# Attended outputs stored in another order, and the first measurement tile prepared inside the interaction stage

**Profile.** One profiled execution on the slowest core, in us unless ns is written; L12 is line 12 of the kernel. 1 busy time (PEld: TensorE's weight loads), 2 busy tenths in 40 slices (PEclk: granted clock), 3 DMA queues, 4 the chain that ended last, 5 costly groups with the idle time before them and its releaser, 6 DMA issues. The chain is left out here.

```text
span 1593.2 us, 27986 instructions
## 1 busy us (share of the span) xinstructions
PE 1388.6 (87%) x10097; PEld 1283.7 (81%) x10097; DVE 1058.1 (66%) x1904; ACT 887.5 (56%) x1530; POOL 268.0 (17%) x195
## 2 busy tenths in 40 slices
PE   6899979989989989993479998999788984699997
PEld 5899879989989989993479887988677863587885
DVE  5600158898888889885233355687687875869873
ACT  3422357677767766763233255676575765656534
POOL 2400023224222422241211211121111100000000
PEclk9999999999999999997789999999898987799999
DMA  7233311141132132212777788889996957544401
GB/s 225 88 119 116 112 62 53 66 152 72 53 132 105 53 132 106 105 53 86 142 97 178 128 157 211 192 179 252 216 281 146 254 210 264 193 160 150 148 1 53
DMA packets 93460, 219.11 MB, mean 138 GB/s; under 512 B 8081, under 2 KB 47313, under 8 KB 91217
## 3 DMA queue, kind: packets, MB, share of 16 engines
q1 hardware_dynamic: 58576, 184.67, 32.0%
q0 software_dynamic: 34816, 33.56, 17.0%
HBM read 133.27 MB, written 84.93 MB: 137 GB/s over the span
## 5 line engine op out<-in xcount | busy, mean ns | idle before, releaser
L67 PE MATMUL bank<-hT_hi,fold_hi 128*128 x768 | 220.8, 287 | 8.8 <-DVE fold_lo L873 5.5
L68 PE MATMUL bank<-hT_lo,fold_hi 128*128 x768 | 218.0, 284 | 0.0
L69 PE MATMUL bank<-hT_hi,fold_lo 128*128 x768 | 218.0, 284 | 0.0
L67 PE MATMUL bank<-out_hi,woT_then_measT 128*128 128x256 f32 x512 | 152.2, 297 | 35.8 <-DMA out_lo<-attended 32.9
L67 PE MATMUL bank<-intT_hi,attn_hi 128*128 128x512 f32 x384 | 152.8, 398 | 18.0 <-issue 10.1
L67 PEld LDWEIGHTS bank<-hT_hi,fold_hi 128*128 128x128 f32 x768 | 148.0, 193 | 12.8 <-issue 6.1
L68 PE MATMUL bank<-intT_lo,attn_hi 128*128 128x512 f32 x384 | 152.1, 396 | 0.0
L69 PE MATMUL bank<-intT_hi,attn_lo 128*128 128x512 f32 x384 | 151.6, 395 | 0.0
L68 PEld LDWEIGHTS bank<-hT_lo,fold_hi 128*128 128x128 f32 x768 | 148.1, 193 | 0.0
L69 PEld LDWEIGHTS bank<-hT_hi,fold_lo 128*128 128x128 f32 x768 | 148.1, 193 | 0.0
L69 PE MATMUL bank<-out_hi,woT_then_measT 128*128 128x256 f32 x512 | 147.7, 288 | 0.0
(11 more groups left out here) (235 smaller groups left out, 3848.9 us busy)
## 6 DMA issues: line engine op xcount, KB each, us to landing
attended<-oT_split SPq DMA_DIRECT2D x17, 2048.0 KB, 6.4
carry<-states SPq DMA_DIRECT2D x36, 768.0 KB, 6.2
states<-z_out SPq DMA_DIRECT2D x32, 768.0 KB, 4.2
out_hi<-attended POOLq DMA_DIRECT2D x64, 256.0 KB, 6.3
out_lo<-attended POOLq DMA_DIRECT2D x64, 256.0 KB, 8.6
folded_weights<-fold_out SPq DMA_DIRECT2D x32, 384.0 KB, 2.3
carry<-folded_weights SPq DMA_DIRECT2D x32, 384.0 KB, 4.4
cosines_of_pairs<-cosines SPq DMA_DIRECT2D x36, 256.0 KB, 2.1
```

The source lines that it names most:

```text
L67: nc.tensor.matmul(out, lh, rh, start=first, stop=False)
L68: nc.tensor.matmul(out, lh, rl, start=False, stop=False)
L69: return nc.tensor.matmul(out, ll, rh, start=False, stop=last)
```

**Starting point.**

| | before |
|---|---|
| time, median of 3 (lowest to highest) | 1598.49 us (1595.85 to 1602.69) |
| profiled execution: its time, its span | 1594.95 us, 1593.2 us |
| TensorE busy, share of the span | 1388.6 us, 87% |
| VectorE busy | 1058.1 us, 66% |
| ScalarE busy | 887.5 us, 56% |
| DMA moved, packets | 219.11 MB, 93460 |
| packets under 2 KB | 47313 |

**Reference program.**

```python
# B=1024 tokens, N=4 states, D=512, H=8 heads of HD=64
sr, si = enc(real weights), enc(imaginary weights)            # (B, N, D)
q, k, v (r and i) = heads(s @ W.T + b)                        # (B, H, N, HD)
ar = qr kr + qi ki;  ai = qi kr - qr ki                       # over HD
w = softmax(sqrt(ar**2 + ai**2 + 1e-8) * HD**-0.5)
out_r, out_i = w @ vr, w @ vi                                 # attended outputs (B, N, D)
attn_r, attn_i = out_r @ Wo_r.T + bo_r, out_i @ Wo_i.T + bo_i
R = attn_r @ int_Wr - attn_i @ int_Wi                         # per state n
I = attn_r @ int_Wi + attn_i @ int_Wr
f = cos(arctan2(Ii Rj - Ri Ij, Ri Rj + Ii Ij)) * strength     # (B, N, N, D)
sup_r, sup_i = sum_j f R_j, sum_j f I_j, both / norm
mr = sup_r @ Mr.T - sup_i @ Mi.T;  mi = sup_r @ Mi.T + sup_i @ Mr.T
out = gelu(layernorm(sqrt(mr**2 + mi**2) @ post_W.T + post_b))
```

**Modification.** It has two parts. First, the attended outputs lie in DRAM by quarter, partition, state and half of the heads, with the chunks next to each other and both parts inside a chunk: a store writes eight runs of 2 KB a partition instead of one of 16 KB, and a load reads one run of 8 KB a partition, four loads a step instead of eight with runs of 1 KB. Second, the measurement weights are turned between the interaction stage's last two products, and tile 0's late cosine, its gains and its loads are done in the interaction stage too; tiles 6 and 7 leave one more pair to the measurement stage. The measurement stage begins with the last layer's weights alone, and does tile 1's late pairs and gains behind tile 0's superposition.

```diff
-        oT = sb("oT", [P, HC, N, TQ])
-        oT_ = sb("oT_split", [P, 2, HC, N, TQ], F32R)
+        oT = sb("oT", [P, N, HC, TQ])
+        oT_ = sb("oT_split", [P, N, HC, 2, TQ], F32R)
...
-            def store(it):
+            def store(it, q, c):
+
                 wait_apart(sp, s_split, it + 2)
-                sp.dma_start(f32(o_dram[bass.ds(it, 1)]).rearrange("a p s h n t -> (a p) (s h n t)"),
-                             f32(oT_[:]).rearrange("p s h n t -> p (s h n t)")).then_inc(s_out, 16)
+                to = o_dram[q] if isinstance(q, int) else o_dram[bass.ds(q, 1)].rearrange("a p j c w -> (a p) j c w")
+                sp.dma_start(f32(to[:, :, c] if isinstance(c, int) else to[:, :, bass.ds(c, 1)].rearrange("p j a w -> p (j a) w")),
+                             f32(oT_[:]).rearrange("p n h s t -> p (n h) (s t)")).then_inc(s_out, 16)
...
-    return j < N - 1 or i == 0 or (i == 1 and tile < TILES - 4)
+    return j < N - 1 or i < (2 if tile < TILES - 4 else 1 if tile < TILES - 2 else 0)
...
-        o_ = pair("out", [P, RI, KD, TQ])
+        o_ = sb("out_parts", [P, RI, KD, 2, TQ], F32R)
...
-                for x in range(2):
-                    for ri in range(RI):
-                        for hh in range(HC):
-                            src = o_view[q, :, ri * HD:(ri + 1) * HD, x, hh, n, :].rearrange("c p t -> p c t")
-                            pool.dma_start(o_[x][hh * HD:(hh + 1) * HD, ri], src).then_inc(s_oin, 16)
+                for ri in range(RI):
+                    for hh in range(HC):
+                        src = o_dram[q, ri * HD:(ri + 1) * HD, n * HC + hh, 1:KD + 1]
+                        pool.dma_start(o_[hh * HD:(hh + 1) * HD, ri].rearrange("p c s t -> p c (s t)"), src).then_inc(s_oin, 16)
...
+            def turn_meas(j):
+                ri, m = MJ[j]
+                if j == 0:
+                    pe.wait_ge(s_ahi0, n_a * STEPS)
+                    pe.wait_ge(s_meas, 16 * RI)
+                if j >= ZB:
+                    pe.wait_ge(s_tlo, turn_0(N) + j - ZB + 1)
+                for k in range(KD):
+                    mm = nc.tensor.transpose(banks[j % ZB][:, k * P:(k + 1) * P], rows[:, ri, m, k * P:(k + 1) * P], const.ident[:])
+                mm.then_inc(s_tf, 1)
+
-            def product(s):
+            def product(s, beside=()):
                 n, q = step_of(s)
-                pe.wait_ge(s_alo, 3 * (s + 1))
+                if s < STEPS - 1:
+                    pe.wait_ge(s_alo, 3 * (s + 1))
                 pe.wait_ge(s_tlo, turn_0(n + 1))
                 for t in range(TT):
 
                     at_least(pe, s_m, TT * (s - 1) + t + 1)
-                    for i in Z_ORDER:
+                    for nth, i in enumerate(Z_ORDER):
+                        if s == STEPS - 1:
+                            pe.wait_ge(s_alo, 3 * s + nth + 1)
...
+                        for j in beside[3 * t + nth:3 * t + nth + 1]:
+                            turn_meas(j)
...
-                    product(s - 1)
-            product(STEPS - 1)
+                    product(s - 1, range(4) if s == STEPS - 1 else ())
+            turn_meas(4)
+            turn_meas(5)
+            product(STEPS - 1, range(6, len(MJ)))
...
+            s = STEPS
+            meas_lo((3,))
+            for nth in range(3):
+                attn_lo(s - 1, nth)
+            state(s - 2, 1)
+            mag2(s - 2, 1)
+            meas_lo((4, 5))
+            cosines(s - 2, 0)
+            products(s - 2, 1, False)
+            first_late_mag2()
+            cosines(s - 2, 1)
+            first_late_dots()
+            first_late_cosine()
+            meas_lo((6, 7))
+            first_gains()
+            state(s - 1, 0)
+            products(s - 1, 0, True)
+            state(s - 1, 1)
+            mag2(s - 1, 1)
...
-            for j, (w, m) in enumerate(TJ):
-                ps = banks[TB + j % NTB]
-                at_least(pe, s_tlo, j - NTB + 1)
+            for m in range(KD):
                 for k in range(KD):
-                    mm = nc.tensor.transpose(ps[:, k * P:(k + 1) * P], w_rows[w][:, m, k * P:(k + 1) * P], const.ident[:])
+                    mm = nc.tensor.transpose(banks[TB + m][:, k * P:(k + 1) * P], shared.post_rows[:, m, k * P:(k + 1) * P], const.ident[:])
                 mm.then_inc(s_tf, 1)
-            pe.wait_ge(s_tlo, len(TJ))
             pe.wait_ge(s_const, 3)
             superpose(0)
             norm(0)
+            pe.wait_ge(s_tlo, KD)
             measure(0)
...
-            products(0)
-            dve.wait_ge(s_st, 16)
-            nc.vector.tensor_scalar(st_half[:], st[:], -0.5, None, ALU.mult).then_inc(s_half, 1)
-            turns_lo(range(3))
-            cosines(0)
-            turns_lo(range(3, len(TJ)))
-            gains(0)
             weight(0)
-            products(1)
-            cosines(1)
-            gains(1)
+            for m in range(KD):
+                post_lo(m)
             dve.wait_ge(s_vec, 16 * 3)
             for t in range(TILES):
                 supT_lo(t, 0)
                 supT_lo(t, 1)
+                if t == 0:
+                    products(1)
+                    cosines(1)
+                    gains(1)
+                    weight(1)
+                    products(2)
...
-    attended = nc.dram_tensor("attended", (KD * NQ + 1, P, 2, HC, N, TQ), F32R, kind="Internal").ap()
+    attended = nc.dram_tensor("attended", (NQ, P, N * HC, KD + 1, 2 * TQ), F32R, kind="Internal").ap()
```

More of the change, by code:

```diff
@@ L621, in _ @@
             with sp.Fori(0, KD - 1) as c:
-                with sp.Fori(0, NQ - 1) as q:
-                    store(c * NQ + q)
+                store(c * NQ, NQ - 1, c)
+                with sp.Fori(0, NQ - 2) as q:
+                    store(c * NQ + q + 1, q, c + 1)
                 load(c + 1, range(len(VJ)))
-                store(c * NQ + NQ - 1)
+                store(c * NQ + NQ - 1, NQ - 2, c + 1)
             sp.wait_ge(s_flo, (KD + 1) * len(VJ))
@@ L630, in _ @@
                 sp.dma_start(carry.wo_rows[:, ri], wo[ri].rearrange("(m p) d -> p m d", p=P)).then_inc(carry.s_wo, 16)
[L631 to L635, removed]
+            store((KD - 1) * NQ, NQ - 1, KD - 1)
+            with sp.Fori(0, NQ - 1) as q:
+                store((KD - 1) * NQ + q + 1, q, KD)
+            store(STEPS, NQ - 1, KD)
             sp.wait_ge(s_out, 16 * (STEPS + 2))
@@ L954, in __init__, with pair_of, stage_interact @@
         self.z0 = flat[:, 0:N * RI * D].rearrange("p (n r d) -> p n r d", n=N, r=RI)
[L955 to L960, removed]
+        self.gain0 = self.rows[:, 0]
+        self.post_rows = self.rows[:, 1]
+        self.cos = carry.buf[:, 0:len(PAIRS) * D].rearrange("p (c d) -> p c d", c=len(PAIRS))
+        self.st = sb("strengths", [P, TILES, N, N])
+        self.st_half = sb("strengths_minus_half", [P, TILES, N, N])
+        sem = lambda name: E(nc.semaphore(name))
+        self.s_st, self.s_half = sem("strength_in"), sem("strengths_scaled")
+        self.s_post, self.s_z0, self.s_cosin = sem("post_rows_in"), sem("first_z_in"), sem("cosines_in")
+        self.s_dot, self.s_p, self.s_x = sem("late_dot_products"), sem("late_mag2_products"), sem("late_dots")
+        self.s_inv, self.s_newt, self.s_c = sem("late_root_inverse_steps"), sem("late_newton_steps"), sem("late_cosines")
+        self.s_g0, self.s_g = sem("gains_begun"), sem("gains_step")
+LATE = [[p for p, (i, j) in enumerate(PAIRS) if not paired_early(i, j, t)] for t in range(TILES)]
+FIRST = (1, 0, 0, 0)
+NEXT = [(0, 2), (1, 2), (2, 1), (3, 1), (0, 3), (1, 3), (2, 3), (3, 2)]
+def pair_of(i, j):
+    return PAIRS.index((min(i, j), max(i, j)))
+def stage_interact(nc, const, carry, shared, banks, int_r, int_i, bo_cols, o_dram, z_dram, cos_dram, meas_r, meas_i, post_w, strength):
     with ExitStack() as ctx:
@@ L1003, in stage_interact @@
         BESIDE = [range(i * n_t // n_a, (i + 1) * n_t // n_a) for i in range(n_a)]
-        PARTS = (1, 2, 0)
         Z_ORDER = (0, 2, 1)
+        parts = lambda s: (1, 2, 0) if s < STEPS - 1 else Z_ORDER
+        MJ = [(ri, m) for ri in range(RI) for m in range(KD)]
         step_of = lambda s: (s // NQ, s % NQ)
@@ L1061, in store_cosines, with first_tile_old, first_tile_rest, first_tile_cosines @@
                     sp.dma_start(cos_dram[PAIRS.index((i, step_of(s)[0])), rows_of(s, k)], cos[:, b]).then_inc(s_cst[b], 16)
+            def first_tile_old():
+                sp.wait_ge(s_alo, 3 * (STEPS - 1))
+                sp.wait_ge(s_st[0], 16 * ((N - 2) * NQ + 1))
+                for n in range(N - 1):
+                    sp.dma_start(shared.z0[:, n], z_dram[n, 0:P, 0:RI, :]).then_inc(shared.s_z0, 16)
+            def first_tile_rest():
+                sp.wait_ge(s_c, done_last(1))
+                sp.wait_ge(s_st[0], 16 * ((N - 1) * NQ + 1))
+                for i, n in enumerate(PAIRS[-1]):
+                    sp.dma_start(dots[1][:, i], z_dram[n, 0:P, 2, :]).then_inc(s_mags0, 16)
+                sp.wait_ge(s_alo, 3 * STEPS)
```

(81 more changed lines are left out.)

187 lines of the change are left out of this document (109 added, 78 removed).

**Effect.** About level: a run takes 0.41% more time than it did.

| | before | after |
|---|---|---|
| time, median (lowest to highest), 20 runs each | 1596.3 us (1590.37 to 1605.11) | 1603.82 us (1599.01 to 1608.0) |
| ratio to before, 95% interval | | 1.0041 [1.0026, 1.0055] |
| span of the profiled execution | 1593.2 us | 1598.1 us |
| VectorE busy | 1058.1 us | 1057.3 us |
| DMA packets | 93460 | 78467 |

The kernel became slower by 0.4%: 6.5 us by the ratio, 7.5 by the medians; the two profiled executions differ by 4.9. The first view of after is who TensorE waited for in the whole execution (us in total, times, longest).

What follows compares the result with a forecast made beforehand. Between attention and measurement the kernel was taken as bound in turn by TensorE and the loads of attended outputs; 1598.5 - 34 (loads) - 15 (stage's end: 20 off, 5 back) gave about 1549 us, range 1526 to 1576 us.

Steps and rivals of the forecast that it cites:

- 34 us from the loads: Loads of attended outputs in the interaction stage: 14 us off the first two waits, 17 off others, a few more.
- 15 from the stage's end: Between the last interaction product and the first superposition: 20 us off the 41.7 us gap, 5 given back.
- The loads: runs of 8 KB bring them near the hardware queue's 362 GB/s: Loads of attended outputs: a step's 2 MB takes about 6 us of all engines instead of 17; four issues replace eight.
- 14 us off the two longest waits: TensorE's load waits in the first two steps: 14 of 25.5 us go; the rest stays for issue and landing.
- 17 off the others: TensorE's later waits for loads of attended outputs: 17 of the other 25 us go.
- The stores in runs of 2 KB cost nothing: Stores of attended outputs: 2 KB runs lie beside a step of attention and cost nothing.
- The stage will end no earlier, but 20 us come off the gap before the first superposition: Interaction stage's end: VectorE does some 20 us more before evacuating the last product; the gap after it loses 20 us.
- 5 us are given back, as tile 1's gains are not ready: Measurement stage: tile 1's gains are no longer ready when tile 0's measurement ends, which costs 5 us.
- The third late pair of tiles 6 and 7 lies beside TensorE: Measurement stage, tiles 6 and 7: one late pair more, done beside TensorE, with no cost in the sum.
- a slow case of about 1610 us: Strongest way to a slower end, about 1610 us: three conditions together; slower of any kind had chance 0.03.
- Two of its three conditions: Slow case: 8 KB loads as slow as small ones; 2 KB stores and VectorE's longer row before stage's end on path.

**Why the prediction was wrong.**

The forecast was about 1549 us, in a range of 1526 to 1576: 34 us from the loads, and 15 from the stage's end (20 gained, 5 given back). The kernel took 1603.82 us. Both terms failed, by about as much: the loads brought 8 us, 26 less than forecast, and the second part lost 13 where 15 were to be gained.

**The main cause of the measured outcome: the second part moved work to places where TensorE waits for it.** By itself, on the old order of the outputs, it took 1.0084 [1.0057, 1.011] of the time of before, and the new order alone 0.995 [0.9931, 0.9969]; together they took 1.0041 [1.0026, 1.0055]. VectorE is busy 1058.1 us before and 1057.3 after, so its work was moved and not removed. The 24.4 us between the measurement stage's start and the first superposition, which the change cut to 3.4, had not been idle for the other engines: VectorE was busy 19 of those 24 us, tile 1's loads landed in them, and tile 1's late pair and gains followed beside tile 0's superposition. After the change tile 0's share of this work lies ahead of the interaction stage's end, which takes 13.5 us longer from the last attention product on. Tile 1's share stands behind tile 0's superposition, and from there to the end the kernel takes 247.1 us instead of 226.9. With tile 1's late pair and gains left out that stretch took 232.9 us (up to some 4 us of this saving may be the last layer's vectors, which land earlier in that run), with the third late pair of tiles 6 and 7 left out 240.5, and with both left out and the measurement weights loaded one step earlier 224.8; this last kernel took 0.9855 [0.9834, 0.9875] of the time of before.

Point by point:

- *The loads: runs of 8 KB bring them near the hardware queue's 362 GB/s, near 6 us a step instead of 17, 34 us in all.* This step failed: the layout alone gave 8 us. The forecast took 14 us off the two longest waits and 17 off the others. The two longest stayed, 25.2 us together instead of 25.5; the others fell by 14.3, but 5.3 us came back as waits for ScalarE. The 17 us were the queue's share of the engines' span (17.0% of 1593 us over 16 steps), and that is no duration, as it counts packets while they overlap (between 791 and 805 us of before it is 128%): the second step's load was used 12.8 us after its first issue. With runs of 8 KB the share is 10.3 us a load, or 204 GB/s while busy, and the load still took 11.7 us. What bound the load was that each transfer fills 64 partitions: with the data laid out so that one transfer fills 128, the same load took 7.6 us, the queue moved 375 GB/s while busy, near the rate that was forecast, TensorE's waits for all loads went from 36.2 to 14.4 us, and the kernel took 0.9825 [0.9789, 0.986] of before. The stores show the same the other way round: 410 GB/s in one transfer of 128 partitions, 221 in two of 64. The Trainium skill, SBUF — State Buffer, section Door 1, says that partitions 0 to 63 reach only half of the 16 ports that DMA has there, and gives 196 GB/s for a 1 MiB transfer into them and 328 into all. This case agrees: from first issue to use 2.1 MB in 11.7 us are 179 GB/s, and in 7.6 us 276. The Trainium skill, DMA: Bandwidth & Descriptors, section Specifications, puts the smallest transfer for line rate at 512 B. The second step's load agrees as far as it goes: with runs of 1 KB it took 12.8 us where runs of 8 KB took 11.7 to 12.3, all in transfers of 64 partitions; no run here has runs of 1 KB in transfers of 128.
- *The stores in runs of 2 KB cost nothing.* Right as far as the traces show: the median landing went from 6.4 to 6.9 us, beside a step of attention, and the interaction stage began at the same time within half a microsecond.
- *The stage will end no earlier, but 20 us come off the gap before the first superposition.* The gap was right: from the last product's end to that superposition it is 25.4 us instead of 41.7, so 16 came off. For the stage's end the sum has no cost, though the forecast saw some 20 us more of VectorE's work ahead of it, and that failed: it took 13.5 us longer from the last attention product on, and only because the loads had brought 7.9 us by then did the measurement stage start no more than 5.6 us later. TensorE waited 5.9 us for the rows of the measurement weights that it now turns between the last two products, and 3.3 us for a split. VectorE waited 5.0 us for tile 0's squared magnitudes and 4.9 us for ScalarE, which waited as long for tile 0's cosines, did the gains in 5.4 us, and only then took the last product out of its banks. Loading the rows one step earlier gave 4 us of this; the share of VectorE's row is read from its timeline and was not taken away in a run.
- *5 us are given back, as tile 1's gains are not ready.* The mechanism was named, the size was not: 20.2 us were given back. TensorE waited only 1.9 us for tile 1's weighting itself, and the stretch from tile 0's superposition to tile 1's was no longer than before (28.8 and 28.6 us); the cost came after, 9.1 us between tile 1's superposition and tile 2's, since the late pairs and gains of two tiles stood in one stretch. With tile 1's left out that stretch was 26.0 us again. Putting tile 0's amplitude ahead of tile 2's late pair did not help: the wait of 7.6 us became one of 6.7 at the next product, so it is the amount of work there and not this one order.
- *The third late pair of tiles 6 and 7 lies beside TensorE.* Wrong, and put at nothing without a reason: with it left out the kernel took 0.9969 [0.9952, 0.9986] instead of 1.0041, and the two stretches in which VectorE does that pair fell from 31.1 and 30.7 to 26.8 us each, as TensorE no longer waited 5.8 us for amplitudes that come by way of ScalarE and VectorE.

The forecast had a slow case of about 1610 us, and gave slower a chance of 0.03. Two of its three conditions held in part: the first loads stayed about as slow, and VectorE's longer row before the stage's end came onto the path. The third, the stores, did not, and the 20.2 us behind the first superposition were not in it; that the sum comes near 1603.82 is partly luck.

What stays open: loads in transfers of 64 and of 128 partitions were not compared with the number of transfers and the order in DRAM held fixed (going from eight transfers to four had changed the second load by 0.5 us with the layout alone, from 12.8 to 12.3, and the stores argue against both); how the 14.2 us that leaving out tile 1's work saved behind tile 0's superposition divide between that work and the earlier landing of the last layer's vectors, which the same edit brought along and which is worth up to some 4 of them by an estimate from the timelines; whether these vectors, loaded earlier in the changed kernel as it is, would give that much; and whether an order of two engines at once could hide tile 1's work.

**What to carry to other kernels.**

Before a stretch in which the busiest engine idles is cut, ask what the other engines and the loads do in it for the next tiles: that work has to go somewhere, and if the chain through the other engines is as long as the busiest one's, it comes back as waits. Judge a load by its time from issue to use and by the partitions that each transfer fills; the queue's share of the engines' span, where packets overlap, is more than that time, and a rate read from one queue is no promise for transfers of another shape. A combined change hides which half works, so time the halves apart: here one gave 0.5%, and the other took 0.8%.

**What the runs showed of the hardware that was not expected.**

A load of 2.1 MB over the software queue was used 12.8 us after its first issue in runs of 1 KB and eight transfers of 64 partitions, 11.7 to 12.3 us in runs of 8 KB and four, and 7.6 us in runs of 8 KB and two transfers of 128 partitions. A store of 2.1 MB over the hardware queue, in runs of 2 KB, moved 410 GB/s as one transfer of 128 partitions and 221 GB/s as two of 64.

A wait of a few microseconds also cost what TensorE's clock did behind it. In the changed kernel TensorE stood idle for 7.6 us ahead of tile 0's amplitude, and these are the stretches behind that wait (us; busy time of TensorE, weight loads, VectorE, ScalarE and GpSimd; granted clock, DMA share, GB/s):

```profile
1394.70:1399.00 4.30, 4.24 (x19) 3.92 (x20) 2.52 (x5) 4.01 (x9) 0.00 (x0) 0.50 0.90 298
1399.00:1403.00 4.00, 4.00 (x12) 3.24 (x13) 3.97 (x4) 3.93 (x5) 0.00 (x0) 0.56 0.00 0
1403.00:1407.00 4.00, 4.00 (x19) 3.22 (x18) 3.93 (x6) 1.75 (x4) 0.00 (x0) 1.00 0.13 28
```

For some 8 us the clock was at or near the lower of its two levels, 1.2 GHz, and then at 2.4 again. Between the superpositions of tiles 1 and 2 as a whole it was 0.85 in the changed kernel, and 0.93 in the like stretch of before.
